# Low digit of RED computed by GpSimd in the rows with the recurrence, and the second row loop placed without padding

## The chip, the cores and the metric

One core of one Trainium2 chip runs the whole program in a single launch. The metric is the device time in microseconds; lower is better. Three runs of the kernel before took 3995.12, 3995.21 and 3996.76 us, a median of 3995.21.

## The reference

The input is a batch of 4 images of 64 channels, 56 by 56. Four residual blocks follow one another:

- x = x + involution(channel-normalized x): a 1x1 convolution to 16 channels with batch normalization and ReLU, a second 1x1 convolution that makes 49 weights for each of 4 groups and each pixel, and the weighted sum of the 7x7 neighbourhood.
- t = t + mixture of experts(token-normalized t): 16 experts, the best two weighted by a softmax, each silu(x w1) * (x w2) w3.
- x = x + 3x3 convolution of low rank(channel-normalized x).
- t = t + recurrent layer(token-normalized t): `i, g, o = sigmoid, tanh, sigmoid of (x_t U + h V + b)`, `c = h*c + i*g`, `h = o * tanh(c)`, over the tokens in order.

The recurrence is batched over 4 images and runs over 3136 = 56 x 56 tokens, one after the other. Each step needs the one before.

## The kernel before, in words

The image is worked row by row: two images lie on partitions 0 to 63, the other two on 64 to 127, and one row of a pair is TOK = 112 tokens. Row j of the first three blocks is computed while row j - LAG (LAG = 6) of the recurrence runs. So there are three stretches of code on each of TensorE (PE), VectorE (DVE), ScalarE (ACT) and GpSimd (POOL):

- the head: rows 0 to 5, unrolled, without the recurrence (`pe_head_row`, `act_head_row`, `dve_head_row`, `pool_head_row`);
- loop 1: rows 6 to 55, 50 turns, everything together (`rows(engine, LAG, H)`);
- loop 2: rows 56 to 61, 6 turns, the recurrence and what remains without the involution (`rows(engine, H, H + LAG)`).

`rows` (line 358) makes a loop on one engine. Its `hint_back_edge` puts an instruction at the top of each turn that announces the branch back. Its `head_slot` puts the loop's first instruction at slot 0 of a block of that engine's instruction memory; the gap ahead of it is filled with padding, and the engine branches over it.

A turn has 56 steps t of the recurrence. In each step PE adds the products of the last h to the gate bank GATES (`pe_row`, lines 1409 to 1413), ACT takes the tanh (G, line 743), DVE makes the new cell by a scan (line 989), ACT takes its tanh (line 750), DVE makes HR (line 1002), H (line 1005) and HIST (line 1008), and PE begins the next step with HR. Then DVE does `h_times_c` (line 976) for the next step. The rest of the row's work is put between the steps by hand: `Places` (`main_places` for the two loops, `head_places` for the head) gives the step t behind which each piece stands in each engine's order, and `pe_fill`, `act_fill` and `dve_fill` issue it there. POOL has no steps; `pool_row` (line 486) goes through its work in order and waits on semaphores.

The pieces around the change, in the loops:

- PE, t = 2: the 1x1 convolution into TAPB (`CONV1`, six copies of the 16 channels).
- ACT, t = 4 (line 661): RED, the ReLU as f16 on partitions 0 to 95. ACT, t = 5 (line 664): the same ReLU as f32 for partitions 64 to 95, into REDF, which is a part of the PSUM bank TAPB.
- DVE, t = 7 (line 826): RED on partitions 64 to 95 becomes REDF minus RED, the low digit. It raises `redlo_done`.
- ACT, t = 6 (line 634): VE, the variances. POOL then makes the reciprocal root RS_Y (line 383), and RSE (line 386), which PE spreads at t = 10 (line 1144).
- DVE, t = 4, 5, 6, 8 (line 911): DM, the dispatch weights. PE, t = 8 and 9 (line 1323): DT, their transposition into TAPB; the one at t = 8 waits for `redlo_done` in loop 1, since it writes the bank that REDF is read from.
- PE, t = 15 (line 1150): the first taps, which read RED; they wait for `redlo_done` too.
- POOL at the start of its row: the end of the row before has `out_half`, which needs the last step's HIST; then come the wait for VE and RS_Y.

Of the kernel before, what the change touches and what calls it, by code (L numbers as in the profile page):

```python
# [9 lines left out]
ACT = mybir.ActivationFunctionType  # L10
ALU = mybir.AluOpType
# [4 lines left out]
TOK = Q * W  # L16
# [21 lines left out]
LAG = 6  # L38
# [10 lines left out]

Places = namedtuple("Places", """MEAN MEAN_ORDER XC SQ VAR VE RSB RSC CONV1 RELU RED H1 SI H2 DB VV DBS HD W3 TAPA PA TAPD PROD CONV  # L50
LOGIT LG MAX IDX NM TANH PW GAT IXF DM DT DP DPLO DUPX X4 DUP XS OUT3 OUT2 PRE0 COPY RSE""")


def main_places():
    s = [12 + 5 * k for k in range(NG)]
    return Places(
        MEAN=(0, 1), MEAN_ORDER=(0, 1), XC=(1, 2), SQ=3, VAR=(4, 5), VE=6, RSB=(10, 11), RSC=12,
        CONV1=2, RELU=(4, 5), RED=7,
        H1=s, SI=[t + 1 for t in s], H2=[t + 1 for t in s], DB=[t + 2 for t in s], VV=[(t + 2, t + 3) for t in s],
# [9 lines left out]
def head_places():  # L69
    s = [12 + 5 * k for k in range(NG)]  # L70
    return Places(
        MEAN=(2, 6), MEAN_ORDER=(1, 0), XC=(4, 7), SQ=8, VAR=(15, 15), VE=16, RSB=(27, 27), RSC=28,
        CONV1=0, RELU=(1, 1), RED=2,
        H1=[3] + [t + 2 for t in s[:-1]], SI=[4] + [t + 3 for t in s[:-1]], H2=[7] + [t + 3 for t in s[:-1]],
# [22 lines left out]
def build_program(nc, x, conv1_w, bn_gamma, bn_beta, bn_mean, bn_var, conv2_w, conv2_b, gate_w, gate_b,  # L97
                  w1, w2, w3, S1s, S2s, U1s, U2s, conv_bias, U_i, V_i, b_i, U_c, V_c, b_c, U_o, V_o, b_o, out):
    with ExitStack() as ctx:
        def sb(name, shape, dt=F32):  # L100
            return ctx.enter_context(nc.sbuf_tensor(name, shape, dt))

        def pb(name):
            return ctx.enter_context(nc.psum_tensor(name, [128, 512], F32))
# [34 lines left out]
        BN = sb("BN", [96, 2])  # L139
# [7 lines left out]
        W2M = sb("W2M", [128, 2, G, K7 * K7], F16)  # L147
        WT = sb("WT", [128, K7 * K7, 2, G, GC], F16)
        RED = sb("RED", [128, TOK], F16)
        ACC = sb("ACC", [128, 4 * TOK])  # L150
        PD = sb("PD", [128, 4 * TOK])
        PA = sb("PA", [128, 3 * TOK])
# [65 lines left out]
        TAPB = pb("TAPB")  # L218
# [8 lines left out]
        REDF = TAPB[64:96, TOK:2 * TOK]  # L227
# [7 lines left out]
        def means(lstm):  # L235
            return ((H1B, H2B) if lstm else GATES)
# [119 lines left out]
            sp.wait_ge(ostored, 16 + 32 * H)  # L356

        def rows(engine, a, b):
            return nc.Fori(a, b, engines=bass.OrderedEngineSet([engine.engine]), hint_back_edge=True,
                           head_slot={engine.engine: 0})  # L360

        def const(k, like):
            shape = list(like.shape)
# [5 lines left out]
        def window(row_j, i, j0, n):  # L369

            a = XN[:, row_j + i, :, j0:j0 + W]
            return bass.AP(a.tensor, a.offset, [a.ap[0], [1, n], a.ap[1], a.ap[2]])
# [30 lines left out]
        def acc(k):  # L403

            return 2 * k - 1 if k else 0

        def accumulate(pool, j, k):
# [5 lines left out]
            else:  # L413
                pool.wait_ge(acc_step, a)
            pool.tensor_tensor(ACC[:, 0:3 * TOK], ACC[:, 0:3 * TOK], PA[:, :], ALU.add).then_inc(acc_step, 1)
            if k:
                pool.wait_ge(prod_done, 1 + 2 * NT * j + 2 * k + 2)
                pool.wait_ge(acc_step, a + 1)
                pool.tensor_tensor(ACC[:, :], ACC[:, :], PD[:, :], ALU.add).then_inc(acc_step, 1)

        def slot1(pool, j):
            n = 1 + ACN * j + 2 * NT - 1
            pool.wait_ge(acc_step, n)
            pool.tensor_tensor(ACC[:, 0:2 * TOK], ACC[:, 0:2 * TOK], ACC[:, 2 * TOK:4 * TOK], ALU.add).then_inc(acc_step, 1)
            pool.wait_ge(acc_step, n + 1)
            pool.tensor_tensor(ACC[:, 0:TOK], ACC[:, 0:TOK], ACC[:, TOK:2 * TOK], ALU.add).then_inc(acc_step, 1)
            pool.wait_ge(acc_step, n + 2)
            pool.wait_ge(cp_step, 1 + CPN * j + 4)
            pool.tensor_tensor(SL[:, 1], ACC[:, 0:TOK].rearrange("z (q w) -> z q w", q=Q), X[:, j, :, :],
                               ALU.add).then_inc(slot1_done, 1)  # L430
# [53 lines left out]
            slot1(pool, j)  # L484

        def pool_row(pool, j, involution):
            pool.wait_ge(ve_done, 1 + 2 * j + 2)
            pool.wait_ge(rsb_done, 1 + j)
            pool.wait_ge(rs_step, 1 + RSN * j)
# [40 lines left out]
            a = 1 + ACN * j  # L530
# [36 lines left out]
        def _(pool):  # L567
# [49 lines left out]
            with rows(pool, LAG, H) as j:  # L617
                pool_row(pool, j, True)
            with rows(pool, H, H + LAG) as j:
                pool_row(pool, j, False)  # L620
# [3 lines left out]
        def act_fill(act, j, t, involution, lstm, experts, pre):  # L624
            P = MAIN if lstm else HEAD
# [31 lines left out]
            if involution:  # L657
                if t == P.RELU[0]:
                    act.wait_ge(conv1_done, 1 + j + 1)
                    act.wait_ge(redlo_done, 1 + j)  # L660
                    act.activation(RED[0:96, :], TAPB[0:96, 0:TOK], ACT.Relu, scale=BN[0:96, 0:1], bias=BN[0:96, 1:2])\
                        .then_inc(relu_done, 1)
                if t == P.RELU[1]:
                    act.activation(REDF, TAPB[64:96, 0:TOK], ACT.Relu, scale=BN[64:96, 0:1], bias=BN[64:96, 1:2])\
                        .then_inc(relu_done, 1)
                if lstm and t in P.TAPA:
                    k = P.TAPA.index(t)
                    act.wait_ge(tapa_done, 1 + NT * j + k + 1)
                    act.wait_ge(acc_step, 1 + ACN * j + (acc(k - 1) + 1 if k else 0))
                    act.activation(PA[:, :], TAPB[:, 0:3 * TOK], ACT.Copy).then_inc(cpa_done, 1)  # L670
# [83 lines left out]
        def act_head_row(act, j):  # L754

            for t in range(W):
                act_fill(act, j, t, True, False, j >= E_SKIP, j >= C_SKIP)
                if j == 0:
                    for k, a in enumerate((0, 32)):
# [56 lines left out]
        def dve_fill(dve, j, t, involution, lstm, experts, pre):  # L816
            P = MAIN if lstm else HEAD
            for n, k in enumerate(P.MEAN_ORDER):
                if t == P.XC[n]:
# [1 line left out]
                    dve.wait_ge(mean_done, 1 + 2 * j + n + 1)  # L821
                    dve.tensor_tensor(XC[:, s].rearrange("z s q w -> z (s q w)"), SL[:, s].rearrange("z s q w -> z (s q w)"),
                                      means(lstm)[k][:, 0:2 * TOK], ALU.subtract).then_inc(xc_done, 1)
            if involution and t == P.RED:
                dve.wait_ge(relu_done, 1 + 2 * j + 2)
                dve.scalar_tensor_tensor(out=RED[64:96, :], in0=REDF, scalar=1.0, in1=RED[64:96, :], op0=ALU.mult, op1=ALU.subtract)\
                    .then_inc(redlo_done, 1)
# [17 lines left out]
            if involution:  # L845
                for h in range(2):
                    if t in [v[h] for v in P.PROD]:
# [3 lines left out]
                        if not lstm and h == 0:  # L851

                            dve.wait_ge(acc_step, 1 + ACN * j + (acc(k - 1) + 2 if k > 1 else 0))
                        dve.wait_ge(tapd_done, 1 + 2 * NT * j + 2 * k + (h + 1 if lstm else 2))
                        dve.tensor_tensor((PD if k else ACC)[:, s].rearrange("z (k q w) -> z k q w", k=2, q=Q),  # L855
                                          TAPB[:, s].rearrange("z (k q w) -> z k q w", k=2, q=Q), window(j, k, 2 * h, 2),
# [76 lines left out]
        def fill_registers(dve, j, t, involution, lstm, experts):  # L933
            P = MAIN if lstm else HEAD
            if not lstm:
                return


            if t < W - 1:
                n = (j - LAG) * W + t + 1  # L940
                dve.to_reg(1 + n + 1)
                dve.to_reg(1 + 2 * n + 2)
            if t == P.GAT:
                dve.to_reg(1 + 2 * j)
                dve.to_reg(1 + j)
                dve.to_reg(1 + GAT * j)
            for n, k in enumerate(P.MEAN_ORDER):
                if t == P.XC[n]:
                    dve.to_reg(1 + 2 * j + n + 1)
            if t == P.DM[0][0] or t == P.LG:  # L950
                dve.to_reg(1 + j + 1)
            if t == P.RED:
                dve.to_reg(1 + 2 * j + 2)
            if t == P.DPLO:
                dve.to_reg(1 + 3 * j + 2)
            if t == OUT_FREE_AT[0]:
                dve.to_reg(1 + 4 * (j - LAG))
            if t == OUT_FREE_AT[1]:
                dve.to_reg(1 + 4 * (j - LAG) + 2)
            if t == P.OUT2 or t == P.OUT3:  # L960
                dve.to_reg(1 + NG * (j + 1))
            if t == P.MAX:
                dve.to_reg(1 + GAT * j + 1)
                dve.to_reg(1 + 2 * j)
            if t == P.IDX:
                dve.to_reg(1 + GAT * j + 2)
            for k in range(NG):
                if experts and t == P.VV[k][0]:
                    dve.to_reg(1 + NG * j + k + 1)
                if involution and k < NT and t in P.PROD[k]:  # L970
                    h = P.PROD[k].index(t)
                    dve.to_reg(1 + 2 * NT * j + 2 * k + h + 1)
                    dve.lower_ap(window(j, k, 2 * h, 2))
# [5 lines left out]
        def dve_row(dve, j, first, before, involution, lstm, experts, pre):  # L979


            for t in range(W):
                if lstm:
# [8 lines left out]
                    if t:  # L992
                        fill_registers(dve, j, t, involution, lstm, experts)
# [15 lines left out]
                    if t == 0:  # L1009

                        fill_registers(dve, j, t, involution, lstm, experts)
                    if t < W - 1:
                        dve.wait_ge(h_done, 1 + n + 1)
                        h_times_c(dve, t)
                dve_fill(dve, j, t, involution, lstm, experts, pre)

        steps = [0]
# [490 lines left out]
```

## Time and profile before

| | |
|---|---|
| median of three runs | 3995.21 us |
| profiled execution, its own time | 3996.03 us |
| its span | 3994.3 us |
| granted clock of TensorE, mean over the span | 0.516 (most of it at 0.5, the lower level) |
| PE busy | 3584.6 us (90%) |
| DVE busy | 3374.4 us (84%) |
| ACT busy | 2527.2 us (63%) |
| POOL busy | 2156.5 us (54%) |
| recurrence, step 0 to step 3135 | from about 197 us to the end |

The span is that of one profiled execution; its own time is 1.7 us longer, and 0.8 us above the median. Busy shares alone do not tell what bounds the kernel: the steps of the recurrence do, and the start time of each G (line 743) marks a step.

### The profile page before, as it was taken

To read this page: it belongs to the slowest core of one execution; us is meant where nothing else is said; L and a number is where in the kernel's file an instruction comes from. 1 tells how busy PE (TensorE), PEld (TensorE's weight loads), DVE (VectorE), ACT (ScalarE), POOL (GpSimd) and SP (SyncE) were. 2 spreads that over 40 slices of the span, in tenths; PEclk is the share of its full clock that TensorE was granted. 3 is DMA by queue.
4 is the path that set the end of the run, shared out by engine and by line. 5 is a ranking of instruction groups with operands and counts; after the bars stand their busy time and mean duration, and the time that the engine had idled before them with its cause. 6 is when DMAs were issued, how large, how long until landed. Compare 5 with 4: busy or idle time off the path is not lost.

```text
span 3994.3 us, 130407 instructions
## 1 busy us (share of the span) xinstructions
PE 3584.6 (90%) x35548; PEld 2659.6 (67%) x35548; DVE 3374.4 (84%) x21816; ACT 2527.2 (63%) x11668; POOL 2156.5 (54%) x3179
## 2 busy tenths in 40 slices
PE   6899999989899999999999999999989899988888
PEld 5666666666666666666666666666666666666665
DVE  6688888888888888888888888888888888888887
ACT  4366666666666666666666666666666666666565
POOL 6655565656565656555555555565655565652222
PEclk7955555555555555555555555555555555555555
DMA  5000000000000000000000000000000000000000
GB/s 74 2 1 1 1 1 1 1 1 1 1 1 1 1 1 1 1 1 1 1 1 1 1 1 1 1 1 1 1 1 1 1 1 1 1 2 1 1 1 1
DMA packets 44538, 11.06 MB, mean 3 GB/s; under 512 B 39914, under 2 KB 44011, under 8 KB 44491
## 3 DMA queue, kind: packets, MB, share of 16 engines
q1 hardware_dynamic: 42378, 10.05, 1.6%
q10 hardware_dynamic: 2112, 0.46, 0.1%
q8 instruction: 20, 0.33, 0.0%
q14 instruction: 28, 0.22, 0.0%
HBM read 7.29 MB, written 3.21 MB: 3 GB/s over the span
## 4 chain that ended last, share of the span: by engine, by line
PE 66%; DVE 14%; ACT 13%; issue 5%; POOL 1%; DMA 0%; DVEq 0%; ACTq 0%; POOLq 0%
PE GATES L1343 14%; PE YB L1163 10%; PE GATES L1413 9%; ACT O L747 7%; PE H1B L1157 7%; ACT G L743 6%; DVE O L998 6%; PE YB L1314 6%; PE TAPB L1150 6%; PE DB L1282 5%; DVE HR L1002 5%; PE DB L1144 3%; PE H2B L1190 1%; PE H1B L1190 1%; PE H2B L1138 1%
## 5 line engine op out<-in xcount | busy, mean ns | idle before, releaser
L743 ACT ACTIVATE G<-GATES 128x12 f32<-128x12 f32 x3136 | 571.1, 182 | 1206.8 <-PE GATES L1413 1195.2
L1413 PEld LDWEIGHTS GATES<-HR,VW 128*128 128x128 f16 x6272 | 421.4, 107 | 601.5 <-issue 556.7
L1343 PE MATMUL GATES<-HR,VW 128*128 128x4 f16 x3136 | 531.8, 170 | 306.9 <-DVE HR L1002 214.0
L989 DVE TENSOR_TENSOR_SCAN CT<-G,CT 128x12 f32<-128x12 f32 x3136 | 586.5, 187 | 247.8 <-ACT G L743 218.7
L747 ACT ACTIVATE O<-G 128x8 f32<-128x8 f32 x3136 | 663.2, 211 | 98.7 <-ACT G L743 0.2
L998 DVE RECIPROCAL O<-O 128x4 f32<-128x4 f32 x3136 | 568.3, 181 | 175.1 <-ACT O L747 0.3
L1409 PEld LDWEIGHTS <-VW 128*128 128x128 f16 x3136 | 457.3, 146 | 354.3 <-issue 317.7
L976 DVE SCALAR_TENSOR_TENSOR CT<-HIST,CT 128x4 f32<-128x4 f32 x3136 | 522.0, 166 | 126.9 <-DVE HIST L1008 13.1
L1413 PE MATMUL GATES<-H,VB 128*128 128x4 f16 x6272 | 619.3, 169 | 0.0
L1413 PE MATMUL GATES<-HR,VW 128*128 128x4 f16 x6272 | 614.5, 168 | 0.0
L1163 PE MATMUL YB<-HD,W 128*64 128x112 f32 x3840 | 596.0, 412 | 1.7 <-DVE HD L869 1.7
L541 POOL TENSOR_TENSOR HD<-VV,DBS 128x448 f32<-128x448 f32 x392 | 443.0, 1130 | 278.2 <-ACT DBS L703 278.2
L1005 DVE TENSOR_TENSOR_SCAN H<-O,CT 128x20 f16<-128x20 f32 x3136 | 588.1, 188 | 0.0
L534 POOL TENSOR_TENSOR PA<-PA,XN 128x336 f32<-128x336 f32 x350 | 293.4, 838 | 449.6 <-ACT PA L670 449.6
L750 ACT ACTIVATE CT<-CT 128x8 f32<-128x8 f32 x3136 | 508.0, 162 | 35.5
L1343 PE MATMUL GATES<-H,VB 128*128 128x4 f16 x3136 | 524.1, 167 | 0.0
L1002 DVE SCALAR_TENSOR_TENSOR HR<-O,CT 128x4 f16<-128x4 f32 x3136 | 497.8, 159 | 1.0
L1150 PE MATMUL TAPB<-RED,WT 128*128 128x112 f16 x2636 | 433.8, 283 | 2.2 <-DVE PD L855 2.0
L1157 PE MATMUL H2B<-XS,WM 128*128 128x224 f16 x1920 | 424.6, 375 | 3.5 <-DVE VV L844 3.3
L1157 PE MATMUL H1B<-XS,WM 128*128 128x224 f16 x1920 | 424.9, 375 | 0.0
L1008 DVE TENSOR_TENSOR HIST<-O,CT 128x4 f32<-128x4 f32 x3136 | 418.1, 133 | 0.0
L1413 PEld LDWEIGHTS GATES<-H,VB 128*128 128x128 f16 x6272 | 416.7, 106 | 0.0
(245 smaller groups left out, 6993.2 us busy)
## 6 DMA issues: line engine op xcount, KB each, us to landing
out_dram<-OUT SPq DMA_DIRECT2D x112, 28.0 KB, 1.9
X<-in_x_dram SPq DMA_DIRECT2D x4, 672.0 KB, 10.9
STG<-in_L_ffn_w_dram SPq DMA_DIRECT2D x4, 512.0 KB, 12.7
U<-in_L_conv_U2s_dram SPq DMA_DIRECT2D x1, 972.0 KB
W<-in_L_ffn_w_dram SPq DMA_DIRECT2D x1, 512.0 KB, 12.0
X<-in_x_dram ACTq DMA_DIRECT2D x4, 112.0 KB, 3.2
S<-in_L_conv_S1s_dram SPq DMA_DIRECT2D x1, 108.0 KB
S<-in_L_conv_S2s_dram SPq DMA_DIRECT2D x1, 108.0 KB
```

Of the source, the lines that this page charges most:

```text
L743: act.activation(G6[:, :, 2:5], gates[c][:, w, :, :], ACT.Tanh, scale=1 / GSCALE).then_inc(step_in, 1)
L747: act.activation(O5[:, :, 1:5:3], G6[:, :, 3:4].broadcast_to([128, B, 2]), ACT.Copy, scale=O_MAX, bias=1.0)\
L976: dve.scalar_tensor_tensor(out=ADD3[:, :, 2], in0=HIST[:, t, :], scalar=0.5, in1=CELL[:, :, 2], op0=ALU.mult, op1=ALU.mult).then_inc(step_ ...
L989: dve.tensor_tensor_scan(CELL.rearrange("z b k -> z (b k)"), G6[:, :, :].rearrange("z b k -> z (b k)")[:, 0::2], ADD3.rearrange("z b k -> ...
L998: dve.reciprocal(O5[:, :, 3], O5[:, :, 1]).then_inc(rec_done, 1)
L1002: dve.scalar_tensor_tensor(out=HR[:, :], in0=O5[:, :, 1], scalar=HSCALE, in1=TC5[:, :, 0], op0=ALU.mult, op1=ALU.mult)\
L1005: dve.tensor_tensor_scan(H5[:, :, :].rearrange("z b k -> z (b k)"), O5[:, :, :].rearrange("z b k -> z (b k)"), TC5.rearrange("z b k -> z ( ...
L1150: last = pe.matmul(bank[:, m * TOK:(m + 1) * TOK], WT[:, i * K7 + j0 + m].rearrange("z p g c -> z (p g c)"), RED[:, :], start=(m == 0), st ...
L1157: last = pe.matmul(bank[:, m * 2 * TOK:(m + 1) * 2 * TOK], WM[:, which, part, EG * k + m, :], XS[:, :], start=(m == 0 and part == 0), stop ...
L1163: last = pe.matmul(YE[64 * p:64 * p + 64, :], W3[:, EG * k + m, :], HD[:, k % 2, m, p, :], start=first, stop=(k == NG - 1 and m == EG - 1) ...
L1343: return pe.add_instruction(mybir.InstMatmult(name=nc.get_next_instruction_name(), engine=mybir.EngineType.PE, start_tensor_calc=False, st ...
L1413: last = pe.matmul(gates[c][:, w, :, SLOT[g]], wt[:, g].rearrange("z m c -> z (m c)"), digit, start=False, stop=True, skip_group_check=True)
```

## The change

RED's low digit is moved from DVE to POOL in loop 1. ACT's second ReLU writes a new f32 tile REDS in SBUF in place of REDF in PSUM. POOL, at the start of its row, waits for its own last addition and for the ReLU, subtracts, and waits for its own result. DVE's instruction at t = 7 goes, with the preparation of its wait value. The head is as before. Loop 2 loses `head_slot` on all four engines; loop 1 keeps it.

```diff
+        REDS = sb("REDS", [128, TOK])
...
         def rows(engine, a, b):
             return nc.Fori(a, b, engines=bass.OrderedEngineSet([engine.engine]), hint_back_edge=True,
-                           head_slot={engine.engine: 0})
+                           head_slot={engine.engine: 0} if a == LAG else None)
...
         def pool_row(pool, j, involution):
+            if involution:
+                pool.wait_ge(oadd_done, 1 + 2 * (j - LAG))
+                pool.wait_ge(relu_done, 1 + 2 * j + 2)
+                pool.tensor_tensor(RED[64:96, :], REDS[64:96, :], RED[64:96, :], ALU.subtract).then_inc(redlo_done, 1)
+                pool.wait_ge(redlo_done, 1 + j + 1)
             pool.wait_ge(ve_done, 1 + 2 * j + 2)
...
                 if t == P.RELU[1]:
-                    act.activation(REDF, TAPB[64:96, 0:TOK], ACT.Relu, scale=BN[64:96, 0:1], bias=BN[64:96, 1:2])\
+                    act.activation(REDS[64:96, :] if lstm else REDF, TAPB[64:96, 0:TOK], ACT.Relu, scale=BN[64:96, 0:1], bias=BN[64:96, 1:2])\
                         .then_inc(relu_done, 1)
...
-            if involution and t == P.RED:
+            if involution and not lstm and t == P.RED:
                 dve.wait_ge(relu_done, 1 + 2 * j + 2)
...
-            if t == P.RED:
-                dve.to_reg(1 + 2 * j + 2)
```

## Rows read from the trace of the kernel before

**Rows 1.** The page's chain that ended last, shares by engine.

```profile
PE 66%; DVE 14%; ACT 13%; issue 5%; POOL 1%; DMA 0%; DVEq 0%; ACTq 0%; POOLq 0%
```

**Rows 2.** Timeline, an undisturbed step: start us, us, engine, line, tile.

```profile
2002.27 0.18 ACT L743 ACTIVATE G<-GATES 128x12 f32<-128x12 f32 x1 [0.61 <-PE GATES L1413]
...
2002.49 0.19 DVE L989 TENSOR_TENSOR_SCAN CT<-G,CT 128x12 f32<-128x12 f32 x1
...
2003.48 0.18 ACT L743 ACTIVATE G<-GATES 128x12 f32<-128x12 f32 x1 [0.16 <-PE GATES L1413]
```

**Rows 3.** Timeline of ACT: first G of turns 2, 50, 52 and 56.

```profile
264.50 0.18 ACT L743 ACTIVATE G<-GATES 128x12 f32<-128x12 f32 x1 [0.34 <-PE GATES L1413]
...
3512.78 0.18 ACT L743 ACTIVATE G<-GATES 128x12 f32<-128x12 f32 x1 [0.34 <-PE GATES L1413]
...
3652.04 0.18 ACT L743 ACTIVATE G<-GATES 128x12 f32<-128x12 f32 x1 [0.34 <-PE GATES L1413]
...
3922.56 0.18 ACT L743 ACTIVATE G<-GATES 128x12 f32<-128x12 f32 x1 [0.35 <-PE GATES L1413]
```

**Rows 4.** Timeline, steps 5 to 9 of one turn of loop 1.

```profile
2233.67 0.40 ACT L664 ACTIVATE TAPB<-TAPB,BN 32x112 f32<-32x112 f32 x1
...
2234.10 0.29 DVE L911 TENSOR_SCALAR DM<-IOT,IXF,PW 112x16 f32<-112x16 f32 x1
...
2234.77 0.23 ACT L634 ACTIVATE VE<-H2B 112x4 f32<-112x4 f32 x2
...
2235.25 1.64 POOL L383 TENSOR_TENSOR RS_Y<-VE,CST 112x8 f32<-112x8 f32 x1 [7.38 <-ACT VE L634]
...
2236.64 0.27 DVE L826 SCALAR_TENSOR_TENSOR RED<-TAPB,RED 32x112 f16<-32x112 f32 x1
2236.68 0.18 ACT L743 ACTIVATE G<-GATES 128x12 f32<-128x12 f32 x1 [0.61 <-PE GATES L1413]
...
2236.95 0.19 DVE L989 TENSOR_TENSOR_SCAN CT<-G,CT 128x12 f32<-128x12 f32 x1
...
2237.06 0.55 PE L1323 MATMUL TAPB<-ID,DM 112*32 112x112 f32 x2 [0.42 <-DVE RED L826]
...
2237.79 0.40 DVE L911 TENSOR_SCALAR DM<-IOT,IXF,PW 112x16 f32<-112x16 f32 x1
2237.94 0.18 ACT L743 ACTIVATE G<-GATES 128x12 f32<-128x12 f32 x1 [0.61 <-PE GATES L1413]
```

**Rows 5.** Timeline, steps 8 to 10 of a turn of loop 2.

```profile
3729.33 0.18 ACT L743 ACTIVATE G<-GATES 128x12 f32<-128x12 f32 x1 [0.61 <-PE GATES L1413]
...
3730.53 0.18 ACT L743 ACTIVATE G<-GATES 128x12 f32<-128x12 f32 x1 [0.61 <-PE GATES L1413]
...
3731.77 0.18 ACT L743 ACTIVATE G<-GATES 128x12 f32<-128x12 f32 x1 [0.64 <-PE GATES L1413]
```

**Rows 6.** POOL in loop 1 by line and shape: its other low digit.

```profile
L528 POOL TENSOR_TENSOR XD<-XN,XD 128x112 f16<-128x112 f32 x98 | 36.7, 396 | 0.0
```

**Rows 7.** Timeline between the last step of loop 1 and loop 2's first.

```profile
3579.24 0.18 ACT L743 ACTIVATE G<-GATES 128x12 f32<-128x12 f32 x1 [0.61 <-PE GATES L1413]
...
3583.41 0.17 DVE L976 SCALAR_TENSOR_TENSOR CT<-HIST,CT 128x4 f32<-128x4 f32 x1 [3.24 <-issue]
...
3584.20 0.18 ACT L743 ACTIVATE G<-GATES 128x12 f32<-128x12 f32 x1 [4.10 <-PE GATES L1413]
```

**Rows 8.** DMA queues (packets, MB, share): 193 to 262; 262 to 3579; 3579 to 3585.

```profile
q14 instruction: 9, 0.07, 0.4%
...
DMA packets 13824, 2.76 MB, mean 1 GB/s; under 512 B 13824, under 2 KB 13824, under 8 KB 13824
q1 hardware_dynamic: 13824, 2.76, 0.4%
...
q14 instruction: 6, 0.05, 2.7%
```

**Rows 9.** One turn of loop 2, then of loop 1: busy us (x instructions) of PE, PEld, DVE, ACT, POOL.

```profile
3651.90:3719.50 67.60, 56.84 (x569) 42.45 (x568) 54.20 (x369) 40.91 (x197) 18.12 (x33) 0.50 0.00 1
3448.00:3515.70 67.70, 61.98 (x620) 45.84 (x619) 58.38 (x385) 44.20 (x207) 38.44 (x56) 0.50 0.00 1
```

## The prediction

> **What bounds the kernel now.** I began with the page's chain of what ended last [rows 1]: PE, DVE and ACT share it 66, 14 and 13%, POOL has 1%. No single engine is full, so the bound is a loop through three of them: the recurrence. The timeline of one step shows it [rows 2]: from one G to the next 3.48 - 2.27 = 1.21 us, and the scan stands 0.22 us behind its G. Anything put between the steps is free as long as the scan keeps that 0.22. So the question for each edit is which steps are longer than 1.21 us, and why.
>
> The row starts tell how much there is to find [rows 3]. 48 turns of loop 1 take 3512.78 - 264.50 = 3248.28 us, 67.672 a turn. 4 turns of loop 2 take 3922.56 - 3652.04 = 270.52, or 67.630. The two loops have the same recurrence, and loop 2 lacks the involution with RED in it. All that the involution costs the steps is thus 0.042 us a turn, 2.1 us over 50 turns. The whole row beside the recurrence is nearly hidden already. Only one other spot sticks out: between the loops a step takes 3584.20 - 3579.24 = 4.96 us [rows 7], 3.75 more than 1.21. These two are all that this change can win.
>
> **Part 1, DVE's subtraction goes.** In step 7 RED starts at 2236.64 and takes 0.27, to 2236.91. The scan of step 8 starts at 2236.95, 0.27 behind its G (2236.68) where 0.22 is usual; this G to the next is 2237.94 - 2236.68 = 1.26 [rows 4]. RED costs 0.05 us in each of 50 turns: 50 x 0.053 = 2.7 us (the rounded starts give 1.26 - 1.21; over a turn it has to fit the 67.672). With it gone this step has 1.21. What is late next is shown by loop 2, where nothing subtracts: step 8 takes 3730.53 - 3729.33 = 1.20, but step 9 takes 3731.77 - 3730.53 = 1.24 [rows 5]. There PE's second DT waits for DM of t = 8, and with step 8 no longer stretched that DM ends later against the next G, so PE comes to HR late. I take 0.03 less rounding, 0.022 a turn, or 1.1 us given back. Net -2.7 + 1.1 = **-1.6 us**. That agrees with the 2.1 us between the loops if a part of those (some 0.01 us a turn elsewhere in the row) stays. Bounds: 0 if something else takes the place at once; -2.7 if step 9 gives nothing back.
>
> **Part 2, POOL's subtraction comes.** The nearest row is POOL's other low digit, f16 from f32 and f16, 128 x 112: 396 ns [rows 6]. RED has the same 112 elements along each partition on 32 of them, so I take 0.40 us. Its place: ACT's second ReLU ends at 2233.67 + 0.40 = 2234.07; POOL reacts to ACT after about 2235.25 - 2235.00 = 0.25 us (VE's end to RS_Y's start) [rows 4], so it runs from about 2234.32 to 2234.72. POOL has been idle for 7.38 us at that time [rows 4], and VE, for which everything behind the new instruction waits anyway, ends at 2235.00. There are 0.28 us to spare for the two more waits, so RS_Y starts where it did: **0 us**. If it were 0.3 us late, RSE would be too, and PE needs that only at t = 10. The cover is the wait for VE; without it the 0.40 would move RS_Y and leave PE's slack of about two thirds of a step. The SP queue sees nothing: the output transfers are released by the additions ahead of the new waits. The first new wait is on POOL's own addition, done before it gets there. Whoever waits for `redlo_done` (DT at t = 8, taps at t = 15, the next row's ReLU) gets it 2 us earlier than now. Bounds: 0 to 50 x 0.05 = 2.7 us, the damage that RED does now from DVE, done from POOL instead.
>
> **Part 3, ACT's ReLU writes SBUF.** 0.40 us into PSUM now [rows 4]; it ends 0.14 us or more ahead of the next G, and ACT's other ReLU at t = 4, which writes SBUF, stretches nothing. 0 us; between -0.7 (if a trace of 0.01 us in the steps around it goes) and 0.
>
> **Part 4, loop 2 without padding.** Now all four engines leave loop 1, branch over the padding and wait for the target's instructions: DVE is idle 3.24 us "on issue" [rows 7], and in that time six packets come on an instruction queue (3579 to 3585) where between 262 and 3579 us there was none, all 13824 packets being the output's on q1 [rows 8]. So code that is entered by a branch and is not there costs about 3 us, and a loop that fits is never fetched again. Without padding the head follows at once in the block that loop 1's end has already brought in, and the engine walks into it. I take the whole 3.75 as saved: **-3.75 us**. Bounds: the next piece of code has to come in time, and it may not; 3 engines with a late piece at 2.95 (3.24 less the 0.29 that DVE idles there in a usual turn: an estimate) would be +8.9.
>
> **The sum.** Against the profiled execution 3996.03 - 1.6 + 0 + 0 - 3.75 = 3990.7. That execution lies 0.82 above the median, so the median to compare with is **3989.9 us**, 0.13% below 3995.21. A measurement of this kernel can tell about 0.2% (8 us) from no change, so this is "the same".
>
> **Rivals.**
> *A, DVE's loop 2 is fetched again on each turn.* This one ends slower than before. DVE has at least 385 + 55 instructions in a turn of loop 1 (the timed ones, and a register bundle in nearly every step) and 369 + 55 in loop 2 [rows 9]. Now loop 2 starts on a block's edge; afterwards at about 440 to 470 slots behind loop 1's aligned start, so it ends near 870 to 900 and touches one piece more. In the trace loop 1, aligned, just stays in. If loop 2 no longer does, each of 5 returns finds its target gone. From the row one miss is at most 2.95; the fetch can begin about a step (1.2 us) ahead of the branch, so I take 1.75, 5 x 1.75 = 8.7: 3989.9 + 8.7 = 3998.6. From 1.07 us a miss on (5.35 gained / 5) the change loses; at the full 2.95 it is 4004.6. For it: the length. [...]
> [...]
> *B, walking in misses once.* Having left by an unannounced exit, an engine may find the next piece not requested, because all it had asked for was the way back. POOL's loop is short, the other three would miss once each, at different times: 3 x 2.95 = 8.9 for 3.75 saved, counted from 3989.9: 3998.8. A and B together: 4007.5.
> *C, POOL and DVE get into each other's way.* DM at t = 8 takes 0.40 beside POOL's RSE where DM at t = 5 takes 0.29, and its step is on time [rows 4]. DM of t = 5 runs 2234.10 to 2234.39, just ahead of the new POOL instruction. If POOL came first, DM would be pushed back 0.40 and the scan of step 6 by about 0.3: 50 x 0.3 = 15, 4005. Against it: ACT ends at 2234.07 and POOL needs 0.25.
> [...]
> *D, a part does nothing:* the step stays at 1.26 for another reason (3991.5), or the 3.75 is needed anyway, for instance because the loader pads or the exit itself costs it (3993.6).
>
> **How the numbers follow.** Forecast 0.45, A 0.22, B 0.13, A with B 0.07, C 0.03, D 0.10. More than 8 us faster (under 3987.2) needs gains beyond all bounds of these rows: 0.03. More than 8 us slower is A with B, C, and the far end of A or B: 0.12. The rest is 0.85. The range reaches down to 3988 (step 9 gives nothing back, ReLU's 0.7 gone) and up to 4001, which takes in A and B at their middle values.
>
> **What would show it.** Right: in loop 1 step 8 at 1.21 and step 9 at about 1.23; POOL's RED of about 0.4 us ends before VE; 67.64 us a turn; the step between the loops at about 1.2; five returns in loop 2 as smooth as now, and instruction packets only in its first turn. Wrong: a long idle "on issue" of DVE at each return of loop 2 and packets in each turn (A); single idle times of 2 to 3 us in loop 2's first turn (B); DM stretched at t = 5 (C).

## The result, and the profile after

The changed kernel takes 4003.50 us (median of 16 runs, 4001.69 to 4006.03) against 3995.16 for the kernel before (16 runs): ratio 1.0021, interval 1.0013 to 1.0029. It is slower by 8.3 us, where 3989.9 was forecast and 4001 was the top of the range. The interval leaves out 1, so the loss is clear of noise, small as it is.

| | before | after |
|---|---|---|
| profiled execution, its own time | 3996.03 | 4003.68 |
| its span | 3994.3 | 4001.6 |
| DVE instructions counted as work | 21816 | 21766 |
| POOL instructions counted as work | 3179 | 3229 |
| packets on instruction queue q14 | 28 | 50 |

The 50 subtractions have gone from DVE to POOL, as intended. The last line of the table is the first hint: the changed kernel's page shows 22 more packets of code on that queue.

```profile
q14 instruction: 50, 0.41, 0.0%
```

Where the time came from is read from the starts of turns. Timeline of ACT, changed kernel: first G of turns 1, 2, 50, 51, 52 and 56 (compare [rows 3] and [rows 7]).

```profile
195.79 0.18 ACT L751 ACTIVATE G<-GATES 128x12 f32<-128x12 f32 x1 [3.44 <-issue]
...
263.88 0.18 ACT L751 ACTIVATE G<-GATES 128x12 f32<-128x12 f32 x1 [0.34 <-PE GATES L1419]
...
3514.87 0.18 ACT L751 ACTIVATE G<-GATES 128x12 f32<-128x12 f32 x1 [0.34 <-PE GATES L1419]
...
3582.59 0.18 ACT L751 ACTIVATE G<-GATES 128x12 f32<-128x12 f32 x1 [0.34 <-PE GATES L1419]
...
3653.35 0.18 ACT L751 ACTIVATE G<-GATES 128x12 f32<-128x12 f32 x1 [0.34 <-PE GATES L1419]
...
3928.73 0.18 ACT L751 ACTIVATE G<-GATES 128x12 f32<-128x12 f32 x1 [0.34 <-PE GATES L1419]
```

- Head and turn 1: turn 2 starts at 263.88, before at 264.50: -0.6. Of this the first G gives -1.0 (195.79, before 196.80), although the head's code is unchanged; in the executions shown here it stands anywhere from 193.7 to 198.8. Turn 1 itself is 0.4 longer: its steps 0 and 30 take 1.35 and 1.42. (Step 30 of turn 1 takes 1.42 to 1.44 in every kernel here that subtracts on POOL and 1.21 in every one that does so on DVE; why is open.)
- Loop 1, turns 2 to 49: (3514.87 - 263.88) / 48 = 67.729 a turn, before 67.672. **+2.7**, where -1.6 was forecast.
- Turn 50 and the entry to loop 2: 67.72 in place of 3584.20 - 3512.78 = 71.42. **-3.7**, as forecast.
- Loop 2, first turn: 70.76 in place of 3652.04 - 3584.20 = 67.84. **+2.9**.
- Loop 2, turns 2 to 5: (3928.73 - 3653.35) / 4 = 68.845 in place of 67.630. **+4.9**; the rest to the span's end is 72.87 in place of 71.74, **+1.1**.

The sum is +7.3, the difference of the spans. Both halves of the change lose. What was saved at the entry came in full, and loop 2 then cost 2.4 times as much.

**Loop 2.** Timeline of the changed kernel at the start of turn 52, and two single stalls in its first turn.

```profile
3590.62 0.19 DVE L995 TENSOR_TENSOR_SCAN CT<-G,CT 128x12 f32<-128x12 f32 x1 [1.85 <-issue]
...
3607.72 0.21 ACT L755 ACTIVATE O<-G 128x8 f32<-128x8 f32 x1 [1.41 <-issue]
...
3653.35 0.18 ACT L751 ACTIVATE G<-GATES 128x12 f32<-128x12 f32 x1 [0.34 <-PE GATES L1419]
3654.59 0.17 DVE L982 SCALAR_TENSOR_TENSOR CT<-HIST,CT 128x4 f32<-128x4 f32 x1 [1.50 <-issue]
3654.79 0.21 ACT L755 ACTIVATE O<-G 128x8 f32<-128x8 f32 x1 [1.26 <-DVE CT L982]
...
3655.79 0.18 ACT L751 ACTIVATE G<-GATES 128x12 f32<-128x12 f32 x1 [0.61 <-PE GATES L1419]
```

At the return DVE stands 1.50 us "on issue" ahead of its first instruction, and ACT waits 1.26 for it. The step takes 3655.79 - 3653.35 = 2.44 in place of 1.21; at the five returns it takes 2.32 to 2.57. In the first turn DVE misses once (1.85, in step 5) and ACT once (1.41, in step 18). That is rival A and rival B together, A at about two thirds of its price and B at a third.

**Loop 1.** Timeline of the changed kernel, steps 5 to 10 of one turn (compare [rows 4]).

```profile
2234.68 0.44 ACT L672 ACTIVATE REDS<-TAPB,BN 32x112 f32<-32x112 f32 x1
...
2235.11 0.50 DVE L919 TENSOR_SCALAR DM<-IOT,IXF,PW 112x16 f32<-112x16 f32 x1
2235.19 0.39 POOL L493 TENSOR_TENSOR RED<-REDS,RED 32x112 f16<-32x112 f32 x1 [6.31 <-ACT REDS L672]
2235.26 0.18 ACT L751 ACTIVATE G<-GATES 128x12 f32<-128x12 f32 x1
...
2236.35 1.64 POOL L386 TENSOR_TENSOR RS_Y<-VE,CST 112x8 f32<-112x8 f32 x1 [0.77 <-ACT VE L642]
2236.35 0.29 DVE L919 TENSOR_SCALAR DM<-IOT,IXF,PW 112x16 f32<-112x16 f32 x1
2236.50 0.18 ACT L751 ACTIVATE G<-GATES 128x12 f32<-128x12 f32 x1 [0.46 <-PE GATES L1419]
...
2237.71 0.18 ACT L751 ACTIVATE G<-GATES 128x12 f32<-128x12 f32 x1 [0.61 <-PE GATES L1419]
...
2238.07 1.18 POOL L389 TENSOR_TENSOR RSE<-RS_Y,CST 112x256 f32<-112x256 f32 x2
2238.76 0.52 DVE L919 TENSOR_SCALAR DM<-IOT,IXF,PW 112x16 f32<-112x16 f32 x1
2238.92 0.18 ACT L751 ACTIVATE G<-GATES 128x12 f32<-128x12 f32 x1 [0.61 <-PE GATES L1419]
...
2239.34 0.58 PE L1329 MATMUL TAPB<-ID,DM 112*32 112x112 f32 x2 [0.46 <-DVE DM L919]
...
2240.21 0.18 ACT L751 ACTIVATE G<-GATES 128x12 f32<-128x12 f32 x1 [0.64 <-PE GATES L1419]
```

Step 8 (2237.71 to 2238.92) is 1.21, as forecast, in place of 1.26. But step 6 (2235.26 to 2236.50) is 1.24 and step 9 (2238.92 to 2240.21) is 1.29. Both hold a stretched DM: 0.50 beside POOL's RED, and 0.52 beside RSE. Look at the ends: RED ends at 2235.19 + 0.39 = 2235.58, DM at 2235.61; RSE at 2239.25, DM at 2239.28. A DM that meets RED or RSE ends 0.03 after it, and so in each of the 48 turns from the second on. That is the meeting of rival C. It isn't every POOL instruction that does this: the DM of t = 6 runs inside RS_Y (2236.35, 1.64 us long) and takes its plain 0.29, in all these turns. What sets RS_Y apart was not tried.

RSE begins 0.36 after the G of step 8 here (2238.07 - 2237.71). In the kernel before it was 0.30 after its G (2236.98 - 2236.68, [rows 4]), with the DM of t = 8 taking 0.40; its timeline row:

```profile
2236.98 1.18 POOL L386 TENSOR_TENSOR RSE<-RS_Y,CST 112x256 f32<-112x256 f32 x2
```

### The profile page after: what moved, and what is told of

It is laid out like the page before. It is cut to its first block, busy times and chain, and to the rows that moved or that the text cites. A ratio compares the mean times of both kernels' runs of the same rounds, so it can differ in the third digit from the quotient of the medians.

```text
span 4001.6 us, 130453 instructions
## 1 busy us (share of the span) xinstructions
PE 3581.1 (89%) x35548; PEld 2658.4 (66%) x35548; DVE 3371.1 (84%) x21766; ACT 2530.6 (63%) x11668; POOL 2175.5 (54%) x3229
## 4 chain that ended last, share of the span: by engine, by line
PE 66%; ACT 14%; DVE 13%; issue 5%; POOL 1%; DMA 0%; ACTq 0%; DVEq 0%; POOLq 0%
PE GATES L1349 14%; PE YB L1169 9%; PE GATES L1419 9%; ACT O L755 7%; PE H1B L1163 7%; ACT G L751 6%; DVE O L1004 6%; PE YB L1320 6%; PE TAPB L1156 6%; PE DB L1288 5%; DVE HR L1008 5%; PE DB L1150 3%; PE H2B L1196 1%; PE H2B L1144 1%; PE H1B L1196 1%
```

## The experiments

### Which half costs what

padding_back: the changed kernel with the padding of loop 2 restored.

```diff
-                           head_slot={engine.engine: 0} if a == LAG else None)
+                           head_slot={engine.engine: 0})
```

> The changed kernel with the padding ahead of loop 2 put back on all four engines; POOL's subtraction stays. If the two parts add up as the two traces say (loop 1: 67.727 us a turn against 67.673; loop 2 and the step before it: +5.1 us), this takes 4003.5 - 5.1 = 3998.4 us: a turn of loop 1 stays at 67.73, the step between the loops is 4.97 again, and loop 2's turns are 67.6. Rival: the long turns of loop 1 come from DVE's code lying one instruction further ahead and from the new tile's place, not from POOL; that would show here too, and the next kernels tell it apart. If all of the loss were loop 2's, this would be at 3993.6.

Measured: 3998.65 us (10 runs; before 3995.25; ratio 1.0009, 0.9999 to 1.0018). The medians alone would not tell this from the kernel before; the lengths of the turns do: 67.737 us in loop 1 and 67.64 in loop 2. Steps 6 and 9 keep 1.24 and 1.29, and the step between the loops is 4.76.

no_padding_alone: the kernel before with the other value of this line.

```diff
-                           head_slot={engine.engine: 0})
+                           head_slot={engine.engine: 0} if a == LAG else None)
```

> The kernel before with loop 2 unpadded on all engines, the subtraction left on DVE. Theory (DVE's memory holds four pieces of 128 instructions and its turn now touches five): a turn of loop 1 stays at 67.673, the step between the loops falls to 1.21, loop 2's first turn has single misses of about 1.8 and 1.35 us and each of five returns costs 1.1 to 1.4; 3995.2 + 5.1 = 4000.3 us, and five packets of an instruction queue come in every turn. Rival (the return is slow only together with POOL's longer row): loop 2 is smooth and the time 3991.4.

Measured: 4000.34 us (10 runs; ratio 1.0014, 1.0004 to 1.0023). In loop 1 steps 6 and 8 are 1.220 and 1.260 as before (the turn itself came out at 67.637 and not 67.673, see the last section). The queues of a stretch of 200 us inside loop 2, some three turns, in this kernel:

```profile
q14 instruction: 15, 0.12, 0.2%
```

and DVE's waits from 3660 us to the end (us in total, times, the longest):

```profile
DVE CT L976 <- issue: 5.9, 4, 1.6
```

So five packets of 8 KB come in every turn, and each return costs DVE 1.5 us of idle time, with no subtraction on POOL. The two halves add: +3.4 and +5.1 make 8.5, against 8.3 for both, each known to some 4 us. The rivals of both expectations fall: the returns are slow without POOL's change, and loop 1 is slow with the padding in place. (That expectation's other rival, DVE's code or the new tile's place, is answered in the part on loop 1.)

### Why loop 2 is slow: four pieces of 128 instructions

From the traces' own records, those of registers and semaphores included, DVE issues 466 instructions in a turn of loop 1 (465 after the change) and 437 in a turn of loop 2. The records also have what the two arguments of `rows` put into the code: each turn of each of the four engines begins with a BRANCH_PREFETCH_HINT (56 records an engine), and each engine has 58 records of COMPARE_BRANCH in the kernel before, 56 at the ends of turns and one ahead of each padded loop (DVE's at 3580.16, its next record is the head of loop 2 at 3583.26), and 57 in the changed kernel, where loop 2 is unpadded. No kernel was run without the hint, so what it does to the fetching was not shown.

If DVE's instruction memory holds four pieces of 128, loop 2 fits from a piece's edge. In the changed kernel one more instruction stands between the loops, so loop 2 starts at 466, runs to 902 and touches five. Three kernels vary only where DVE's loop 2 begins; the padding stays, so the way in is as before.

```diff
-                           head_slot={engine.engine: 0})
+                           head_slot={engine.engine: 72 if a == H and engine.engine == mybir.EngineType.DVE else 0})
```

> The kernel before, all engines padded, but DVE's loop 2 begins at slot 72 of its block: 72 + 437 = 509, so it still touches only four pieces of 128. Theory of pieces: as the kernel before, 3995.2, smooth returns and no packets after the first turn. Rival (a head that is not on a piece's edge costs at each return): 5 x 1.2 = +6.

> The same with slot 80: 80 + 437 = 517, so the last 5 instructions lie in a fifth piece. Theory of pieces: the target's piece is asked for only when the fifth is entered, so each return costs about 1.2 us or somewhat more (5 instructions ahead in place of 7), five packets a turn, 3995.2 + 6 = 4001 or a little over. Rival (it is the exit without padding that confuses the fetching): as before, 3995.2.

> The same with slot 110: 110 + 437 = 547, so the last 35 instructions, some four steps, lie in the fifth piece. Theory of pieces: the same five packets a turn as with slot 80, but the target's piece is asked for four steps ahead of the branch and is there in time: smooth returns, 3995.2. After the return the next piece is entered 18 instructions on, about two steps or 2.4 us, which is near the time that a fetch takes, so a small miss of up to 0.5 us a turn may show there. Rival (five pieces cost at each return however long the last one is): +6, 4001.

The same stretch (3735 to 3935 us) and DVE's waits from 3660 us on, slot 72:

```profile
q1 hardware_dynamic: 864, 0.17, 0.4%
...
DVE CT L976 <- DVE HIST L1008: 0.9, 4, 0.2
```

Its queues have no line of q14: no code came. Slot 80:

```profile
q14 instruction: 13, 0.11, 0.2%
...
DVE CT L976 <- issue: 9.7, 4, 2.4
```

slot 110:

```profile
q14 instruction: 15, 0.12, 0.2%
...
DVE CT L976 <- DVE HIST L1008: 2.1, 4, 0.5
...
DVE H L1005 <- issue: 1.1, 4, 0.5
```

| slot | last instruction in the fifth piece | packets a turn | turn of loop 2 (turns 52 to 55) | one execution |
|---|---|---|---|---|
| 0 (before) | none | 0 | 67.630 | 3995.99 |
| 72 | none (509) | 0 | (3924.63 - 3654.09) / 4 = 67.635 | 3998.13 |
| 80 | 5 instructions (517) | 5 | (3932.92 - 3652.14) / 4 = 70.195 | 4009.14 |
| 110 | 35 instructions (547) | 5 | (3927.74 - 3652.95) / 4 = 68.698 | 4002.37 |

Eight instructions of shift, from 72 to 80, turn a loop that is not fetched again after its first turn into one that is fetched in every turn. A head off a piece's edge costs nothing at the returns (72). Where the edges lie is in the records too. Over turns 52 to 55 DVE's next record comes later than in the kernel before by 0.37, 0.24, 0.11 and 0.11 us behind instructions 18, 146, 274 and 402 of a turn with slot 110, and by 0.26, 0.09 and 0.10 us behind 48, 304 and 432 with slot 80. 110 + 18 = 80 + 48 = 128, and the others lie 128 or 256 on: the slot counts from an edge, and the edges are 128 instructions apart. In the first turn of the unpadded loops the long gap comes behind instruction 46 in the changed kernel (1.77 us longer) and 45 in no_padding_alone (2.23), which with 466 and 467 ahead of loop 2's head is the 512th each time. And the lead time matters: with 5 instructions in the fifth piece DVE idles 2.4 us at the return, with 7 or 8 (unpadded) 1.5, with 35 about 0.3 more than with slot 72 (2.1 / 4 for 0.9 / 4). The packets agree. At the start of turn 53 the first of the five comes 0.5 us after the branch with slot 80, 0.4 ahead of it in the changed kernel and 4.3 ahead of it with slot 110.

Two of the three expectations were off in size. Slot 80 was to cost 6 us and cost 13: a return costs 2.1 and not 1.2, and there is 0.24 more in step 5. Slot 110 was to be smooth, with at most 0.5 us a turn at the piece that is entered 18 instructions on. It keeps 1.07 a turn: that miss (0.38 in step 1, the line of H above), 0.25 at the return, and 0.22, 0.11 and 0.11 in steps 18, 34 and 51, where the other pieces' edges lie. In the unpadded kernels, which get five packets a turn too, only the return is longer from the second turn on. So code that is asked for well ahead may still cost something at an edge, and need not; what decides it is open.

The single times scatter by about 2 us and more, much of it in the head: slot 72's 3998.13 has its first step at 198.8 in place of 196.8. From the first G to the span's end slot 72 takes 3797.54 us, the kernel before 3797.47 (with slot 72 the entry is 0.6 shorter and the first turn 0.5 longer), slot 80 3810.37 and slot 110 3803.81.

only_dve_padded: loop 2 padded on DVE alone.

```diff
-                           head_slot={engine.engine: 0})
+                           head_slot={engine.engine: 0} if a == LAG or engine.engine == mybir.EngineType.DVE else None)
```

> The kernel before; loop 2 is padded on DVE alone, unpadded on PE, ACT and POOL. Theory: five smooth returns (no idle time of DVE, no packets after the first turn); the miss at step 5 of the first turn goes, that at step 18 stays if it is ACT's; the step between the loops is long by DVE's entry alone, about 1.21 + 2.9. About 3995.2 - 0.8 + 1.35 = 3995.8. Rival (misses come from unpadded code on any engine): returns cost 1.1 to 1.4 us as before.

Measured: 3993.49 (one execution; before 3995.99 beside it). This is no gain: the first G stands at 193.70 in place of 196.80, and from there to the end it takes 3797.73 us for 3797.47. Returns are smooth (turns of 67.64) and between the first turn and the loop's end no code comes: PE, ACT and POOL can go unpadded here without being fetched again. The stall of step 18 stayed, so it is ACT's. The entry:

```profile
3577.66 0.18 ACT L743 ACTIVATE G<-GATES 128x12 f32<-128x12 f32 x1 [0.34 <-PE GATES L1413]
3580.36 0.17 DVE L976 SCALAR_TENSOR_TENSOR CT<-HIST,CT 128x4 f32<-128x4 f32 x1 [2.96 <-issue]
...
3581.55 0.18 ACT L743 ACTIVATE G<-GATES 128x12 f32<-128x12 f32 x1 [0.61 <-PE GATES L1413]
```

DVE's own wait of 2.96 costs the step 3581.55 - 3577.66 = 3.89. With all engines padded it was 4.96 (4.3 to 5.0 in the other kernels with loop 2 fully padded), and the rest of it was PE's wait, not DVE's. PE, unpadded, delayed no step, neither here nor later.

### Why loop 1 is slow: DM behind POOL

dm5_moved_to_7: padding_back with one place changed.

```diff
-        GAT=0, IXF=3, DM=((4, 5), (6, 8)), DT=(8, 9), DP=10, DPLO=11, DUPX=44, X4=47, DUP=54, XS=55, OUT3=54, OUT2=53,
+        GAT=0, IXF=3, DM=((4, 7), (6, 8)), DT=(8, 9), DP=10, DPLO=11, DUPX=44, X4=47, DUP=54, XS=55, OUT3=54, OUT2=53,
```

> padding_back with one move only: DVE's DM of t = 5 stands at t = 7; POOL subtracts where the change put it. Theory (POOL's subtraction holds up just this DM): step 6 goes from 1.243 to 1.207, nothing holds up a DM at t = 7, and step 9 stays at 1.29 since RSE and the DM of t = 8 are as they were or 0.03 us apart; a turn 67.74 - 0.04 = 67.70, the time 3998.65 - 1.8 = 3996.9. Rival (step 6 is long because ACT's ReLU or the waits of POOL changed): step 6 stays at 1.243.

Measured: 3997.37 (one execution); a turn of loop 1 is 67.694, in padding_back 67.737. Timeline, step 6:

```profile
2235.39 0.39 POOL L493 TENSOR_TENSOR RED<-REDS,RED 32x112 f16<-32x112 f32 x1 [6.31 <-ACT REDS L672]
2235.47 0.18 ACT L751 ACTIVATE G<-GATES 128x12 f32<-128x12 f32 x1
...
2236.67 0.18 ACT L751 ACTIVATE G<-GATES 128x12 f32<-128x12 f32 x1 [0.46 <-PE GATES L1419]
```

POOL's RED is where it was, DM is not beside it, and step 6 takes 2236.67 - 2235.47 = 1.20. Step 9 stays at 1.29. The rival (the ReLU, the waits) falls for step 6.

red_later_on_pool: padding_back, but POOL subtracts after RSE, where it waits for RSB anyway; PE's DT waits for the ReLU alone, since nothing reads TAPB for RED any more.

```diff
             if involution:
-                pool.wait_ge(oadd_done, 1 + 2 * (j - LAG))
-                pool.wait_ge(relu_done, 1 + 2 * j + 2)
-                pool.tensor_tensor(RED[64:96, :], REDS[64:96, :], RED[64:96, :], ALU.subtract).then_inc(redlo_done, 1)
-                pool.wait_ge(redlo_done, 1 + j + 1)
             pool.wait_ge(ve_done, 1 + 2 * j + 2)
...
             rsqrt_spread(pool, rs_step, 1 + RSN * j)
+            if involution:
+                pool.wait_ge(rs_step, 1 + RSN * j + 3)
+                pool.wait_ge(relu_done, 1 + 2 * j + 2)
+                pool.tensor_tensor(RED[64:96, :], REDS[64:96, :], RED[64:96, :], ALU.subtract).then_inc(redlo_done, 1)
+                pool.wait_ge(redlo_done, 1 + j + 1)
...
                     if involution and lstm and m == 0:
-                        pe.wait_ge(redlo_done, 1 + j + 1)
+                        pe.wait_ge(relu_done, 1 + 2 * j + 2)
...
             if t == P.DT[0]:
                 pe.to_reg(1 + 2 * j + 1)
-                pe.to_reg(1 + j + 1)
+                pe.to_reg(1 + 2 * j + 2)
```

> As padding_back, but POOL subtracts after RSE, where it otherwise waits for RSB, and PE's DT waits for the ReLU in place of the subtraction. Theory (DVE's DM at t = 5 is held up while POOL's subtraction runs, and the two extra waits make RS_Y and RSE late by 0.08 us, so that RSE holds up DM at t = 8): step 6 goes back from 1.241 to 1.207 or 1.220, step 9 from 1.294 to about 1.23 as in loop 2, a turn to 67.63 to 67.65, the time to about 3993.5. Rival (the new place of PE's DT in step 8 costs step 9, whatever POOL does): step 9 stays at 1.29.

> red_later_on_pool, timed in rounds. Its one execution had plain steps of 1.200 to 1.207 where others have 1.207, worth some 4 us of its 3987.96. If that was the execution and not the kernel, the median is 3992 to 3994: DM of t = 8 still meets RSE, step 9 is 1.23 to 1.25. If the kernel's code gives the shorter steps, it is 3988 again.

Measured: 3987.96 once, then 3992.98 (10 runs; before 3995.81 beside them; ratio 0.9993, 0.9984 to 1.0002). The first number was the execution: 3987.96 is outside the ten runs' 3991.58 to 3995.76. The interval of the ten includes 1; a turn of loop 1 is 67.634, 0.10 less than in padding_back. Timeline of the later one, steps 8 to 10:

```profile
2234.69 0.18 ACT L751 ACTIVATE G<-GATES 128x12 f32<-128x12 f32 x1 [0.61 <-PE GATES L1419]
...
2234.99 1.18 POOL L389 TENSOR_TENSOR RSE<-RS_Y,CST 112x256 f32<-112x256 f32 x2
2235.74 0.47 DVE L919 TENSOR_SCALAR DM<-IOT,IXF,PW 112x16 f32<-112x16 f32 x1
2235.90 0.18 ACT L751 ACTIVATE G<-GATES 128x12 f32<-128x12 f32 x1 [0.61 <-PE GATES L1419]
...
2237.13 0.18 ACT L751 ACTIVATE G<-GATES 128x12 f32<-128x12 f32 x1 [0.64 <-PE GATES L1419]
```

RSE begins 0.30 after the G of step 8, where it began 0.36 after it in the changed kernel; DM takes 0.05 less, and step 9 falls from 1.29 to 1.23, loop 2's value. DM ends with RSE again, 0.03 behind it (2234.99 + 1.18 = 2236.17, and 2235.74 + 0.47 = 2236.21, by rounded rows). PE's other wait came in with the same run and was not tried alone; that step 9 is long by this DM is shown by the next kernel. The new tile is the same as in padding_back and DVE's code as long, so the other rival of that run falls too.

red_later_dm_at_7: as well, DVE's last DM takes the place that its subtraction had.

```diff
-        GAT=0, IXF=3, DM=((4, 5), (6, 8)), DT=(8, 9), DP=10, DPLO=11, DUPX=44, X4=47, DUP=54, XS=55, OUT3=54, OUT2=53,
+        GAT=0, IXF=3, DM=((4, 5), (6, 7)), DT=(8, 9), DP=10, DPLO=11, DUPX=44, X4=47, DUP=54, XS=55, OUT3=54, OUT2=53,
```

> As red_later_on_pool, and DVE's last DM stands at t = 7 in place of 8, where the subtraction used to be. Theory: this DM ends before RSE begins and before PE needs it, so steps 8 and 9 are both 1.207; a turn 67.61 to 67.62; 3992.5 us. Loop 2's step 9 falls from 1.23 to 1.207 as well. Rival (something else is late in step 9): it stays at 1.23.

> red_later_dm_at_7, timed in rounds: 3991.9 to 3992.5, since a turn is 67.62 in place of 67.67 (50 x 0.053 = 2.7) and loop 2's step 9 is short too (0.15).

Measured: 3991.96 once, then 3991.50 (11 runs; before 3995.81; ratio 0.9989, 0.9980 to 0.9998). Timeline, steps 8 to 10:

```profile
2235.25 0.18 ACT L751 ACTIVATE G<-GATES 128x12 f32<-128x12 f32 x1 [0.61 <-PE GATES L1419]
...
2235.55 1.18 POOL L389 TENSOR_TENSOR RSE<-RS_Y,CST 112x256 f32<-112x256 f32 x2
...
2236.46 0.18 ACT L751 ACTIVATE G<-GATES 128x12 f32<-128x12 f32 x1 [0.61 <-PE GATES L1419]
...
2237.66 0.18 ACT L751 ACTIVATE G<-GATES 128x12 f32<-128x12 f32 x1 [0.61 <-PE GATES L1419]
```

No DM meets RSE, and every step from 0 to 18 is 1.21. A turn is (3510.12 - 264.99) / 48 = 67.607, 0.065 us less than before. This is the best that moving the subtraction gave here. The DM at t = 7 with POOL's subtraction left in its first place was not run.

### The version that beats both

best_pad_dve_act: red_later_dm_at_7 with loop 2 padded on DVE and ACT, unpadded on PE and POOL.

> dm_at_7 with loop 2 padded on DVE and ACT and unpadded on PE and POOL. From only_dve_padded: the step at the entry is 3.89 in place of 4.96 (DVE's wait for its code remains, PE's longer one goes), and its 1.15 at step 18 was ACT's, which padding ACT removes, hidden behind DVE's entry. So 1.1 less than dm_at_7: 3991.0 us. Rival: ACT's entry comes out longer than DVE's and nothing is won: 3992.2.

Measured: 3991.44 (11 runs, 3989.89 to 3993.65; ratio 0.9990, 0.9981 to 0.9999). The entry:

```profile
3575.06 0.18 ACT L751 ACTIVATE G<-GATES 128x12 f32<-128x12 f32 x1 [0.61 <-PE GATES L1419]
...
3578.61 0.18 ACT L751 ACTIVATE G<-GATES 128x12 f32<-128x12 f32 x1 [2.69 <-issue]
3579.11 0.17 DVE L982 SCALAR_TENSOR_TENSOR CT<-HIST,CT 128x4 f32<-128x4 f32 x1 [3.11 <-issue]
...
3580.30 0.18 ACT L751 ACTIVATE G<-GATES 128x12 f32<-128x12 f32 x1 [0.61 <-PE GATES L1419]
```

Two steps take 3580.30 - 3575.06 = 5.24 in place of 2.41, so the entry costs 2.8, where it cost 3.75. ACT's and DVE's waits overlap, as hoped. In the medians the 0.9 does not show: 3991.44 and 3991.50 are the same. Both are some 4.3 us (0.11%) below the kernel before, by intervals that end just under 1, and 12 below the changed one.

## Why the prediction was wrong, point by point

- **What bounds the kernel**: right. The steps of the recurrence set the time, and all gains and losses are whole or part steps.
- **Part 1, DVE's subtraction goes**: right. Step 8 came out as said (1.26 to 1.21). The give-back in step 9 was seen by the right mechanism (PE's second DT waits for DM of t = 8) and nearly in size: where RSE keeps its place (red_later_again) step 9 is 1.234, 0.027 a turn for the 0.022 forecast. That makes 50 x (0.054 - 0.027) = 1.35 us won, for 1.6; with part 3 below it is the 50 x (67.672 - 67.634) = 1.9 us by which red_later_again's loop 1 is shorter. In the changed kernel step 9 gives back 1.292 - 1.207 = 0.085 a turn, 4.3 us in place of 1.1, and the difference belongs to part 2.
- **Part 2, POOL's subtraction comes**: this is the step that failed in loop 1, twice over. "0 us", with 0.28 us to spare, rested on POOL reacting to ACT after 0.25. That was read from VE to RS_Y, where two register instructions of POOL lie between the wait and the work. Here ACT's ReLU ended at 2234.68 + 0.44 = 2235.12 and POOL began at 2235.19, after 0.07. So it met the DM of t = 5, which the text had put safely ahead of it. The duration was right (0.39 for 0.40).
- **Part 2, its second fault**: "RS_Y starts where it did", and if RSE were late "PE needs that only at t = 10". The new waits were not free: VE's end to RS_Y is 0.31 in place of 0.25, so RSE came 0.06 later against the steps (0.36 after the G of step 8 in place of 0.30). It is not PE that feels this but DVE, whose DM of t = 8 ends 0.03 behind RSE. The rows had a DM of 0.40 beside RSE, and the text used it for rival C alone. How long after the G of step 9 this DM ends (mean of the turns) gives step 9: 0.25 us in the kernel before and 1.207, 0.30 in its loop 2 and 1.228, 0.31 in red_later_again and 1.234, 0.36 in the changed kernel and 1.292. Part 2 thus cost 0.036 in step 6 and 0.058 in step 9, 4.7 us over 50 turns, where its bound was 2.7.
- **Rival C** therefore happened, at a tenth of its price: step 6 is 1.243, without POOL's RED beside DM 1.207, since DM was pushed back by 0.21 and not 0.40 and much of that is hidden in the step. It was given 0.03. Its other half, what POOL's lateness does three steps later, was in no branch.
- **Part 3, ReLU into SBUF**: 0 was about right. Its bound of a gain was real: the 0.013 by which step 6 was above a plain step is gone in red_later_again, where the DM of t = 5 is in its old place and POOL is not beside it (0.65 us in all). The ReLU itself takes 0.44 there in place of 0.40. Its new target was not tried alone.
- **Part 4, no padding**: the 3.75 was saved at the entry, and the step that failed was to count what follows it as free ("the engine walks into it"). Rivals A and B both held. A measured 1.11 to 1.37 at each return, 5.96 in all, for the 8.7 of the text. No run shows the 1.2 us by which the fetch was to begin ahead of the branch: the turn's first packet came 0.4 ahead of it in the changed kernel, 0.5 behind it with slot 80 and 4.3 ahead with slot 110. B measured 1.77 + 1.35 = 3.1 for 8.9, on DVE and ACT alone. The price of 2.95 for an edge reached without its code was too high: 1.15 to 2.05 in the unpadded kernels. A's reason was right (one piece more than fits), and the body lengths needed for it had been read from the rows. That the loop, moved by 440 to 470, touches another piece no row said, since none gave the size of a piece, nor that four pieces are all that stay: the first is shown by the edges 128 instructions apart with slots 80 and 110, the second by slots 72 and 80. That the head lies in code which is there already was right for the first 46 instructions of DVE's loop 2.
- **The numbers**: the branch "A with B" was 4007.5 and got 0.07; with loop 1 as forecast it would have been measured at 4003.5 - 4.3 = 3999.2, inside the range. The measured 4003.5 lies above it because loop 1 was wrong as well.

On DVE 509 instructions counted from an edge stay and 517 do not (slots 72 and 80). Code comes in single packets of 8 KB, five in a turn of 437 instructions and at five places apart (no_padding_alone, 15 packets in some three turns). Where DM meets RED or RSE, DM ends 0.03 after it. It is not the first to start that goes on undisturbed, at least by the profile's stamps: DM's start is stamped 2235.11, POOL's RED 2235.19, and DM is the one that waits (0.50 in place of 0.29). And RS_Y, which starts ahead of a DM or with it, does not hold it up (0.29 inside its 1.64).

## What to carry to other kernels

Count an engine's instructions in a loop before you touch what stands ahead of it. On DVE a body of 437 fitted from one place and not from another eight instructions on, and then every turn paid 1 to 2.6 us. Padding one engine's loop can be needed (DVE's here: without it each return cost 1.2 us) where padding another's only costs (PE's: an entry of 4.96 and not 3.89). When work goes to GpSimd, list the VectorE instructions that it will run beside (DM took 0.50 beside RED in place of 0.29), and also those that run beside GpSimd's next work, which the new wait makes later (0.06 us here); a free place for it is where GpSimd waits and VectorE has nothing of the kind that waited here, and a place that the moved work leaves free on VectorE may be worth more than the work itself.

## What the runs showed of the hardware that was not expected

- A fetch ahead of need can still cost: with slot 110, 0.1 to 0.4 us at each of five places a turn; in the unpadded kernels nothing at the four places beside the return.
- PE and the two others differ after an exit without padding. PE's next code was requested near its new loop head (a 16 KB packet at 3582.75, loop 1 left at 3581.2) and PE delayed no step; DVE's and ACT's came only when they ran into the edge (8 KB packets at 3588.87 and 3605.91). Why is open; it was not tried.
- A plain step is 1.207 us in most executions, and 1.200 in a part of the steps of some. That is 0.5% of a step, some 20 us if it held throughout. It is most of why one execution of a kernel whose median is 3992.98 took 3987.96: three tenths of its steps in loop 1 were the short ones, 4 us in all. Why is open. A single time does not measure a change of 0.1% here, the length of chosen steps does.
